# Building one-hot routing tables in four quarters with wide comparisons, sharing the group norm, and a shorter expert table

## The diff under test

- Group norm: ScalarE normalises two of the four images (`GN_DVE = 2`) with scale and a new bias `gshift`; VectorE does the other two. `norm_w` is made while VectorE would wait for the reciprocal root.
- Row tables: the 58 comparisons of 128 elements on VectorE and 6 on GpSimd become four comparisons of 128 x 16 elements on VectorE. They read `grid`, which ScalarE writes once into the space of `w2_sb`, and bf16 copies of the numbers; the innermost index runs over pairs, so the output is written with a stride of 128 elements. The factor n + 1 moves from `hot_row` to `hot_num`, as a further multiplication there.
- The tables come in four quarters, each with its own 16 matmuls (`invert`), set into the fold pipeline ahead of chunks 12, 16, 19 and 21. The load of w2 is issued after the grid's last use.
- The LayerNorm scale of `xt` moves to a later place in VectorE's order, after two products of the second pair of experts. `hot_row` of quarters 2 and 3 lies in the space of `xt` and waits for the stores of `hoods`.
- Expert table: one comparison, one reduction and one copy instead of nine dependent operations.
- Indices: four operations of the arithmetic fall away (a maximum, a reciprocal, a product and a rounding, with a copy in their place), and GpSimd's first gather waits for `src_idx` alone. Its three low parts (`split_low_of`) come after the first gather.

```diff
...
+HOT = 16
...
+        beyond = part(turn, at_scratch, [TILES, E - 1], 1)
+        expert_f = part(turn, at_scratch + TILES * (E - 1), [TILES], 1)
+        hot_rows_sb = [v.bitcast(BF16).rearrange("p (n r) -> p n r", r=128)
+                       for v in (arena[:, sq_at:sq_at + 64 * W], turn[:, 0:64 * W])]
+        def hot_row(q):
+            return hot_rows_sb[q // 2][:, q % 2 * HOT:(q % 2 + 1) * HOT, :]
+        grid = (w2_sb[:, :, :, :].rearrange("p e j c -> p (e j c)")[:, 0:128 * HOT // 2].bitcast(BF16)
+                .rearrange("p (r n) -> p r n", n=HOT))
...
-            sp.dma_start(w2_sb[:, :, :, :], w2).then_inc(ld["w2"], 16)
...
+            sp.wait_ge(grid_read, 1)
+            sp.dma_start(w2_sb[:, :, :, :], w2).then_inc(ld["w2"], 16)
...
-                if i == 1:
-                    pool.wait_ge(row_ready, 1)
-                    for h in range(TOP):
-                        for n in range((h + 1) * W - HOT_POOL, (h + 1) * W):
-                            last = pool.tensor_scalar(hot_row[:, n, :], cst_half(SLOT_ROW), row_no[:, n:n + 1], n + 1.0,
-                                                      ALU.is_equal, ALU.mult)
-                        last.then_inc(hot_pooled, 1)
...
+                if t == 0:
+                    for e in range(SPLIT_FIRST):
+                        split_low_of(e)
+            pool.wait_ge(index_ready, 2)
...
+            act.activation(grid[:, :, :], cst(SLOT_ROW).unsqueeze(2).to_broadcast([128, 128, HOT]), ACT.Copy).then_inc(grid_ready, 1)
+            act.wait_ge(gshift_ready, 1)
+            for q in range(GL):
+                at = slice(q * W // GL, (q + 1) * W // GL)
+                for b in range(GN_DVE, B):
+                    v = columns(x0_sb)[:, at, b * H:(b + 1) * H]
+                    last = act.activation(v, v, ACT.Identity, scale=grstd[:, 0, b:b + 1], bias=gshift[:, b:b + 1])
+                last.then_inc(gn_act, 1)
...
+            def invert(q):
+                pe.wait_ge(hot_ready, q + 1)
+                for n in range(HOT):
+                    last = mm(ps[:, 0, 0:2 * TILES], hot_row(q)[:, n, :], hot_num[:, n, :, :].rearrange("p v t -> p (v t)"),
+                              q == 0 and n == 0, q == INVERT - 1 and n == HOT - 1)
+                last.then_inc(slot_ready, 1)
...
+                if n == 0:
+                    dve.wait_ge(ld["const"], 2 * 16)
+                    dve.wait_ge(ld["gain"], 16)
+                    dve.wait_ge(ld["lnb"], 16)
+                    dve.tensor_copy(pair_half, cst(PAIR_NO)[:, 0:TOP * W])
+                    step(dve.tensor_tensor(norm_w[:, :, :], ident[0:CO, 0:CO].unsqueeze(1).to_broadcast([CO, E, CO]),
+                                       gain_sb[:, :].unsqueeze(2).to_broadcast([CO, E, CO]), ALU.mult))
+                    dve.tensor_copy(norm_w[0:C, :, C], lnb_sb[:, :]).then_inc(normw_ready, 1)
...
+                    dve.scalar_tensor_tensor(gshift[:, :], gmean[:, 0, :], -1.0, grstd[:, 0, :], ALU.mult, ALU.mult).then_inc(gshift_ready, 1)
                 for q in range(GL):
                     at = slice(q * W // GL, (q + 1) * W // GL)
-                    for b in range(B):
+                    for b in range(GN_DVE if n == 0 else B):
...
-            dve.wait_ge(tsd_out, 1)
-            step(dve.reciprocal(trstd[:, :], tsd[:, :]))
...
-            dve.tensor_tensor(xt[:, 1:W + 1, 0:C], xt[:, 1:W + 1, 0:C], trstd[:, :].unsqueeze(2).to_broadcast([P, W, C]),
-                              ALU.mult).then_inc(xt_ready, 1)
...
+            fold_pair(1, range(CHUNKS - 2))
+            dve.wait_ge(tsd_out, 1)
+            step(dve.reciprocal(trstd[:, :], tsd[:, :]))
...
+            dve.tensor_tensor(xt[:, 1:W + 1, 0:C], xt[:, 1:W + 1, 0:C], trstd[:, :].unsqueeze(2).to_broadcast([P, W, C]),
+                              ALU.mult).then_inc(xt_ready, 1)
...
+            def match(out, rows, numbers, q):
+                return dve.tensor_tensor(out.rearrange("p n r -> p r n"), grid[:, 0:rows, :],
+                                         numbers[:, q * HOT:(q + 1) * HOT].unsqueeze(1).to_broadcast([P, rows, HOT]), ALU.is_equal)
+            def hot_rows(q):
+                if q == INVERT // 2:
+                    dve.wait_ge(hoods_stored, 16 * HOOD_STORES)
+                match(hot_row(q), 128, row_half, q)
+            def hot_numbers(q):
+                if q:
+                    dve.wait_ge(slot_ready, q)
+                match(hot_num[:, :, 1, :], TILES, tile_half, q).then_inc(hot_tiled, 1)
+                dve.wait_ge(hot_tiled, q + 1)
+                dve.tensor_scalar(hot_num[:, :, 0, :], hot_num[:, :, 1, :], cst_col(PART_NO), None, ALU.mult)
+                dve.tensor_tensor(hot_num[:, :, 1, :], hot_num[:, :, 1, :],
+                                  pair_half[:, q * HOT:(q + 1) * HOT].unsqueeze(2).to_broadcast([P, HOT, TILES]), ALU.mult).then_inc(hot_ready, 1)
+            fold_pair(1, range(CHUNKS - 2, CHUNKS))
+            dve.wait_ge(grid_ready, 1)
+            hot_rows(0)
+            hot_numbers(0)
             fold_pair(2, range(CHUNKS - 2))
-            dve.wait_ge(k_halved, 1)
-            for h in range(TOP):
-                at = slice(h * W, (h + 1) * W)
-                for n in range(h * W, (h + 1) * W - HOT_POOL):
-                    dve.tensor_scalar(hot_row[:, n, :], cst_half(SLOT_ROW), row_no[:, n:n + 1], n + 1.0, ALU.is_equal, ALU.mult)
-                if h == 0:
-                    fold_pair(2, range(CHUNKS - 2, CHUNKS))
-                else:
-                    fold_pair(3, range(CHUNKS - 2))
-                if h:
-                    dve.wait_ge(slot_ready, h)
-                dve.tensor_tensor(hot_num[:, :, 1, :], cst(TILE_NO)[:, 0:TILES].unsqueeze(1).to_broadcast([P, W, TILES]),
-                                  tile_no[:, at].unsqueeze(2).to_broadcast([P, W, TILES]), ALU.is_equal).then_inc(hot_tiled, 1)
-                dve.wait_ge(hot_tiled, h + 1)
-                dve.tensor_scalar(hot_num[:, :, 0, :], hot_num[:, :, 1, :], cst_col(PART_NO), None, ALU.mult).then_inc(hot_ready, 1)
+            hot_rows(1)
+            hot_numbers(1)
+            fold_pair(2, range(CHUNKS - 2, CHUNKS))
+            fold_pair(3, range(CHUNKS - 4))
+            hot_rows(2)
+            hot_numbers(2)
+            fold_pair(3, range(CHUNKS - 4, CHUNKS - 2))
+            hot_rows(3)
+            hot_numbers(3)
+            dve.wait_ge(hot_ready, INVERT)
+            dve.sem_inc(grid_read, 1)
+            dve.tensor_tensor(beyond[:, :, :], cst(TILE_NO)[0:1, 0:TILES].unsqueeze(2).to_broadcast([1, TILES, E - 1]),
+                              run[0:1, 3, E:2 * E - 1].unsqueeze(1).to_broadcast([1, TILES, E - 1]), ALU.is_ge).then_inc(beyond_ready, 1)
             fold_pair(3, range(CHUNKS - 2, CHUNKS))
-            dve.tensor_scalar(tile_e[:, 0, :], cst(TILE_NO)[0:1, 0:TILES], run[0:1, 3, E:E + 1], None, ALU.is_ge).then_inc(tile_counts, 1)
-            for e in range(1, E):
-                dve.wait_ge(tile_counts, e)
-                dve.scalar_tensor_tensor(tile_e[:, e % 2, :], cst(TILE_NO)[0:1, 0:TILES], run[0:1, 3, E + e:E + e + 1],
-                                         tile_e[:, (e - 1) % 2, :], ALU.is_ge, ALU.add).then_inc(tile_counts, 1)
-            dve.wait_ge(tile_counts, E)
-            step(dve.tensor_scalar(expert[:, :], tile_e[:, (E - 1) % 2, :], E - 1.0, None, ALU.min))
-            dve.wait_ge(slot_ready, TOP)
+            dve.wait_ge(beyond_ready, 1)
+            step(dve.tensor_reduce(expert_f, beyond[:, :, :], AX.X, ALU.add))
+            step(dve.tensor_copy(expert[:, :], expert_f))
+            dve.wait_ge(slot_ready, INVERT)
             step(dve.tensor_copy(slot_n[:, :], ps[:, 0, TILES:2 * TILES]))
-            step(dve.tensor_scalar(slot_k[:, :], slot_n[:, :], 1.0, None, ALU.max))
-            step(dve.reciprocal(slot_k[:, :], slot_k[:, :]))
-            step(dve.tensor_tensor(slot_p[:, :], ps[:, 0, 0:TILES], slot_k[:, :], ALU.mult))
-            step(dve.tensor_scalar(slot_p[:, :], slot_p[:, :], ROUND, -ROUND, ALU.add, ALU.add))
-            step(dve.tensor_scalar(slot_f[:, :], slot_n[:, :], 0.5, None, ALU.is_ge))
+            dve.tensor_copy(slot_p[:, :], ps[:, 0, 0:TILES])
+            dve.tensor_scalar(slot_f[:, :], slot_n[:, :], 0.5, None, ALU.is_ge)
...
+            dve.tensor_scalar(src_idx[:, :], slot_s[:, :], 0.0, None, ALU.max).then_inc(index_ready, 1)
+            dve.wait_ge(index_ready, 1)
...
```

More of the change, by code:

```diff
@@ L213, in program @@
         wt = part(wt_whole, 0, [E, KC - KA, INNER])
-        spare, spare_whole = (E - 2) * 2 * KA * INNER, (E * KW - 2 * (KC - KA)) * INNER
+        spare = (E - 2) * 2 * KA * INNER
         k_sb = sb("k_sb", [128, (SORTING - SPECTRAL) * 128])
@@ L218, in program @@
         half = sb("half", [C, B])
+        gshift = sb("gshift", [C, B])
         x0_all = arena[:, spare:spare + TOK]
         x0_sb = x0_all[0:C, :]
-        hot_row = x0_all.bitcast(BF16).rearrange("p (n r) -> p n r", r=128)
```

(78 more changed lines are left out.)

## The computation

```python
def _gn(v, G=32, eps=1e-05):
    B_, C_, H_, W_ = v.shape
    g = v.reshape(B_, G, C_ // G, H_, W_)
    m = jnp.mean(g, axis=(2, 3, 4), keepdims=True)
    s = jnp.var(g, axis=(2, 3, 4), keepdims=True)
    return ((g - m) / jnp.sqrt(s + eps)).reshape(v.shape)

# x is (4, 96, 32, 32); E = 8 experts, INNER = 384, K = 2
def _expert(x, g, b, W1, B1, DW, BDW, W2, B2):
    mean = x.mean(axis=1, keepdims=True)
    var = x.var(axis=1, keepdims=True)
    xn = (x - mean) / jnp.sqrt(var + EPS) * g[None, :, None, None] + b[None, :, None, None]
    h = jnp.einsum('bchw,ic->bihw', xn, W1) + B1[None, :, None, None]
    h = conv3x3_depthwise(h, DW) + BDW[None, :, None, None]
    h = jax.nn.gelu(h, approximate=False)
    return jnp.einsum('bihw,ci->bchw', h, W2) + B2[None, :, None, None]

logits = jnp.einsum('bchw,ec->behw', x, wg) + bg[None, :, None, None]
vals, idx = jax.lax.top_k(softmax(logits), K)
# every position takes its two experts' outputs, weighted by vals / sum(vals)

x = x + moe(_gn(x))
x = x + spectral(_gn(x))
```

## Baseline

| | |
|---|---|
| device time, median of 3 | 575.94 us |
| profiled execution | 577.94 us, span 576.0 us |
| busy PE, PEld | 470.9 us (82%), 423.7 us (74%) |
| busy DVE, ACT, POOL | 406.0 us (70%), 197.6 us (34%), 232.0 us (40%) |
| chain that ended last | PE 68%, DVE 20%, DMA 4%, ACT 2%, POOL 2% |

### Profiler output for the unedited kernel

One profiled execution on the slowest core, in us unless ns is written; L12 is line 12 of the kernel. 1 busy time (PEld: TensorE's weight loads), 2 busy tenths in 40 slices (PEclk: granted clock), 3 DMA queues, 4 the chain that ended last, 5 costly groups with the idle time before them and its releaser, 6 DMA issues.

```text
span 576.0 us, 10033 instructions
## 1 busy us (share of the span) xinstructions
PE 470.9 (82%) x2704; PEld 423.7 (74%) x2705; DVE 406.0 (70%) x675; ACT 197.6 (34%) x475; POOL 232.0 (40%) x259
## 2 busy tenths in 40 slices
PE   0667767259999999999999999999999945297574
PEld 0666656159999999999999999999999933285442
DVE  4798899757777777777777777777777617838634
ACT  0145674313333333333333233323333206024254
POOL 0414735223444443443344334434443259925330
PEclk9997886769999999999999999999999986587779
DMA  8507700467777666555655666666665435000003
GB/s 220 171 0 165 167 2 2 118 168 215 207 205 207 200 194 203 199 198 194 200 199 199 199 199 199 199 199 199 200 198 170 120 121 215 1 1 0 0 1 110
DMA packets 58256, 85.89 MB, mean 149 GB/s; under 512 B 8388, under 2 KB 49476, under 8 KB 58006
## 3 DMA queue, kind: packets, MB, share of 16 engines
q1 hardware_dynamic: 49540, 50.29, 29.3%
q0 software_dynamic: 7952, 35.23, 20.0%
q10 hardware_dynamic: 738, 0.05, 0.1%
HBM read 42.84 MB, written 10.13 MB: 92 GB/s over the span
## 4 chain that ended last, share of the span: by engine, by line
PE 68%; DVE 20%; DMA 4%; issue 2%; POOL 2%; ACT 2%; SPq 1%; DVEq 0%; POOLq 0%
PE ps L848 62%; PE ps L975 4%; DVE arena L1320 3%; DMA k_early<-in_const 2%; DVE hood L1241 2%; DVE arena L1222 1%; DVE tile_e L1337 1%; DMA hood<-hood 1%; PE ps L910 1%; DVE stats L1195 1%; DVE arena L1327 1%; DVE tvar L1254 1%; PE ps L1162 1%; DMA hood<-hoods,src_idx 1%; DVE tail L1494 1%
## 5 line engine op out<-in xcount | busy, mean ns | idle before, releaser
L848 PE MATMUL ps<-wt_parts,hood_parts 128*128 x852 | 186.7, 355 | 15.6 <-DVE hood_parts L1423 15.6
L848 PEld LDWEIGHTS ps<-wt_parts,hood_parts 128*128 128x128 f32 x852 | 144.7, 191 | 16.7 <-issue 16.1
L571 POOL DMA_INDIRECT mixed<-loop_sb,dst_idx x71 | 70.1, 987 | 176.2 <-DVE loop_sb L1413 172.2
L1407 DVE STREAM_TRANSPOSE ps<-hood 128x896 f32<-128x896 f32 x71 | 130.5, 1838 | 13.7 <-DMA hood<-hood 8.6
L732 ACT ACTIVATE loop_sb<-ps 128x384 f32<-128x384 f32 x71 | 34.9, 491 | 223.6 <-PE ps L848 223.6
L1417 DVE COPY loop_sb<-ps 128x384 f32<-128x384 f32 x71 | 39.6, 558 | 67.5 <-PE ps L975 67.3
L848 PE MATMUL ps<-wt_high,hood_parts 128*128 x284 | 73.3, 339 | 0.0
L848 PEld LDWEIGHTS ps<-w_sb,loop_sb 128*128 128x128 f32 x426 | 58.5, 191 | 19.6 <-issue 1.0
L566 POOL DMA_INDIRECT hood<-hoods,src_idx x48 | 47.7, 994 | 35.7 <-DMA hood<-hood 16.6
L848 PE MATMUL ps<-w_sb,loop_sb 128*128 x426 | 57.2, 270 | 0.7 <-DVE loop_sb L1417 0.7
L848 PE MATMUL ps<-wt_whole,loop_sb 128*128 x142 | 57.3, 484 | 0.0
(11 more groups left out here) (241 smaller groups left out, 653.8 us busy)
## 6 DMA issues: line engine op xcount, KB each, us to landing
hood<-hood SPq DMA_DIRECT2D x192, 112.0 KB
hood<-loop_sb SPq DMA_DIRECT2D x92, 112.0 KB
hoods<-turn SPq DMA_DIRECT2D x4, 1164.0 KB, 17.0
tail<-mixed SPq DMA_DIRECT2D x8, 384.0 KB, 6.1
arena<-in_x SPq DMA_DIRECT2D x4, 384.0 KB, 6.9
w_sb<-in_w SPq DMA_DIRECT2D x1, 1152.0 KB, 15.0
hood<-in_x SPq DMA_DIRECT2D x1, 1152.0 KB, 7.0
out<-hood SPq DMA_DIRECT2D x6, 192.0 KB, 2.1
```

What stands on the lines that cost most here:

```text
L571: pool.indirect_dma_start(mixed[:, :], bass.IndirectOffsetOnAxis(ap=dst_idx[:, t:t + 1], axis=0), res[:, t % RING, :], None).then_inc(scat ...
L848: return pe.matmul(o, lhsT, rhs, start=first, stop=last, **more)
L1407: dve.transpose(turned.rearrange("p (k i t) -> p t k i", k=KC, t=QUART), quarters_sb[s % TURN].rearrange("p (t j k) -> p t k j", t=QUART, ...
```

## A guess before measuring

VectorE's chain ahead of the tile loop was taken as the bound; group norm 4.3, norm_w about 1, tables 8, expert table 6 and gather 3 gave 22 us, less 6 left 16: 575.9 - 16 = 560 us, range 554 to 568.

## Measured

Change in run time: +6.9%.

The kernel after took 616.68 us, the median of 4 runs (614.15 to 620.63), against 576.02 us of the kernel before: a ratio on record of 1.0688, 95% interval 1.0645 to 1.0732 (the two medians alone divide to 1.0706). It is 40.7 us slower. The profiled execution took 614.15 us, with a span of 612.3 us.

The account below looks back on a forecast made before the run.

Parts of the forecast that it names:

- What bounds the kernel there: Ahead of the tile loop: VectorE's chain from group norm to index lists bounds the kernel; shortening it brings the loop forward.
- The cost of the tables: Row and number tables on VectorE: saving 3 us at the slow rate, some 15 at the fast; 8 us taken.
- the slow bound: Row tables on VectorE: rate of the table comparison, 2508 ns for 2272 elements, putting four comparisons at 9.0 us.
- strided output as the way to a slower time: Table comparisons at half the slow rate or worse add 15 us, plus store waits: about 580 us; chance of slower 0.04.
- Group norm: Start of VectorE's chain: moving half of the group norm to ScalarE saves half of 8.6 us, 4.3 us.
- norm_w: In the group norm on VectorE: making it during a wait saves about 1 us.
- Expert table and gather: End of VectorE's chain: expert table saves 6 us; gather starting after src_idx, with less arithmetic, saves 3 us.
- What was taken off: Ahead of the loop: 6 us deducted for weight chunks, store waits, w2 load and second gather behind low parts.
- all 22: VectorE's chain ahead of the loop: 22 us, the summed savings before the deduction of 6 us.
- The wait for the stores: Third quarter of the tables: waits for neighbourhood stores that start later; one reason for the 6 us deduction.

## Looking back

### Why the prediction was wrong

The prediction was 560 us, 16 us faster; the kernel took 616.68 us, 40.7 us slower. The main cause is that the new comparisons write two-byte results with a large step between neighbouring writes. Eight comparisons took 61.7 us of VectorE's time. With them written side by side, and nothing else of the change undone, they took 16.3 us and the kernel 576.02 us, the time of the kernel before.

**What bounds the kernel there: right.** The prediction had VectorE's order of work set the start of the loop, and it did. The strided tables made it longer, and the first matmuls of the loop moved from 121.45 to 162.47 us, 41.0 us. The loop and what follows did not become slower: 449.8 us against 454.6.

**The cost of the tables: the step that failed.** The prediction bounded their cost by the rates of two operations of the kernel before, 2508 ns and 842 ns for 2272 elements, and both of those write side by side. Four row tables were put at 3.0 to 9.0 us and took 37.1; four number tables were put at about 5 us or less and took 24.6. The rate was 4.5 and 5.4 ns a result where the slow bound was 1.1 (of the 5.4 ns some is time in which GpSimd was also at work: the one number table that ran ahead of its products took 4.7). The same comparison by itself took 9.26 us with the writes 256 bytes apart and 1.23 us with them side by side, with the same reads. Writing only the two number tables of the kernel before in that way took them from 5.0 to 19.9 us and the kernel from 575.93 to 589.36 us. The prediction did name strided output as the way to a slower time, but with half the slow rate as its measure, 15 us, 580 us and a chance of 0.04. The measured rate was a quarter to a fifth of the slow one, not half, and since both rows that the rates came from write side by side, this outcome deserved a far larger chance.

On the reach of that step, the Trainium skill, page "Vector Engine (DVE) Microarchitecture Reference", section 5.2, has VectorE stream at full rate only in runs of at least two adjacent four-byte words, and gives 1.71 ns a column for an output that hops 4 KiB at every element and 2.50 to 2.51 ns for a step of 24 words. The four-byte comparison here, 3.60 us for 2048 or 1.76 ns each, is close to the first; two-byte results took 4.5 ns, and for those the measurement decides.

**The tables would not have given 8 us either.** Written side by side they still cost 27.8 us against 23.6 us before. The factor that moved to the number tables costs 5.3 us of its own, and the scaling 6.2 us instead of 1.7: one of its four operations took 0.53 us, the others, which ran while GpSimd made a product, 1.8 to 1.9 us each. Two of the eight comparisons, too, took longer than their like while GpSimd made a product (2.69 us instead of 1.34, and 2.69 instead of 2.29).

**Group norm: the gain came, but the 8.6 us were read wrongly.** The term was 4.3 us, half of 8.6. VectorE's eight operations took 2.7 us, 5.9 us less. In the kernel before, the median of its sixteen operations was 0.40 us, but one took 1.87 us, while GpSimd made its first products; so the 8.6 us held waits as well as work. In the kernel with the tables side by side GpSimd makes these products later, from 24.1 us on, and there two operations of the next step, the variances, took 1.9 and 1.6 us instead of 0.55. Of this and of norm_w, about 4 us arrived at the end of the variances, which finished at 35.3 us instead of 39.2; up to 1.5 us of that is luck, as the constants that the group norm waits for had landed at 14.64 us instead of 16.15.

**Expert table and gather: right in size, and the expert table in part by luck.** The expert table's comparison, reduction and copy take 0.67 + 0.65 + 0.18 = 1.5 us against about 7, and the first gather starts 0.3 us after `src_idx`. But in the kernel before, three of the seven like operations of the expert table took about 1.75 us each and the other four 0.29 us, in the very time in which GpSimd ran its three low parts (the chain that ended last, and GpSimd's timeline, each with start us, us):

```profile
93.83 1.77 DVE tile_e L1337
...
95.63 1.75 DVE tile_e L1337
...
97.40 1.75 DVE tile_e L1337
```

```profile
93.71 5.35 POOL L558 TENSOR_TENSOR whole_parts<-wt_whole,wt_high 128x768 fp32r<-128x768 f32 x3
```

So about 4.4 of the 6.4 us that the prediction read as the work of the expert table were this collision between the two engines. The change moved the low parts behind the first gather, and the collision went with them: one VectorE operation of 71 elements took 6.14 us, from 144.51 on, instead of 0.23, while GpSimd ran its low parts from 145.22 to 150.56 us.

**What was taken off: 6 us, where all 22 went.** With the tables written side by side the kernel took 576.02 us, so none of the 22 us was left. Its trace, against that of the kernel before, shows where they went (four pieces of its chain that ended last: start us, us, what):

```profile
59.68 22.59 DMA hoods<-turn
...
82.29 2.29 DVE turn L1334
...
116.62 1.79 DVE ps L1437
...
120.23 6.84 PE ps L871 x26
```

- The first table starts at 60.89 us instead of 65.62, 4.7 us sooner; about 2 us of this only because two products of the folds now come later.
- From there to the end of the last table it takes 36.2 us instead of 26.5. The tables are 4.2 us dearer, the two products add about 2 us, and VectorE sits idle for 3.7 us: 2.9 us for matmuls and transposes of TensorE and 0.8 us for the neighbourhood stores.
- From the last table to the finished `src_idx` it takes 4.4 us instead of 11.6, by the shorter expert table and arithmetic. So `src_idx` is done at 101.43 us instead of 103.73, and the first gather starts at 101.72 us instead of 106.09.
- The first transposition of gathered rows starts at 116.62 us instead of 117.85. In the kernel before VectorE waited for the rows there; now it comes to them without a wait, held up by the collision with the low parts, 5.9 us. The first matmul of the loop follows at 120.23 us instead of 121.45.

The wait for the stores was one of the reasons that the prediction gave, and it weighs more than its 0.8 us of idle time. The scale of xt, moved to a later place, was done at 55.7 us instead of 44.1, and the chain that ended last runs through the stores from 59.68 to 82.27 us, where the third row table starts. Two operations of 32 elements in that scale, now placed where GpSimd makes its products, took 1.70 us each instead of 0.19; this delay lies on that chain. VectorE work saved between 55.7 and 82.3 us could not have brought that table forward.

Putting the low parts ahead of the gather did not help: three operations took 1.74 us each, the gather waited 5.9 us, and the kernel took 578.96 us against 576.94. What the kernel would take with no collision at all stays open.

### What to carry to other kernels

Before several small VectorE operations are replaced by a wide one, look at the innermost step of its output. Here 2048 two-byte results took 1.23 us side by side, 2.41 us at a step of 4 bytes, 4.65 us at 8 and about 9 us from 16 bytes on, so the order of the loops alone costs up to 7.5 times; a rate may be carried over only from a row with the same width and step. If there is a choice, let the reads take the step (3.82 us, with an operand repeated along the inner index; 2.29 us with the repeat alone). Before a term is taken from the total of a group of operations, look at its median against its longest: here 8.6 us of group norm and 6.4 us of expert table held waits for GpSimd, which the change moved to other operations and did not remove. So when an operation is moved in one engine's order, look at what GpSimd runs at that time.

### What the runs showed of the hardware

- The price of a strided write doubles with each doubling of the step up to 16 bytes and is flat beyond: 1.23, 2.41, 4.65 and 9.22 us for steps of 2, 4, 8 and 16 bytes, then 8.70 to 9.26 us up to 256 bytes. In this run two-byte results cost 2.6 times as much as four-byte ones at the same 256 bytes (9.26 and 3.60 us), and a copy half as much as the two-operand comparison (4.72 and 9.26 us).
- The comparison ran at 0.6 ns a result with all operands two-byte and side by side (1.23 us for 2048), and at 1.1 ns (2.29 us) once an operand was repeated along the inner index. The Trainium skill, page "VectorE: DVE Perf Modes", section "What auto-detection actually checks", has two elements a cycle when every tensor is 16-bit with a step of 1; these two rows agree.
- A VectorE operation with two inputs in SBUF waits while GpSimd runs one that reads SBUF. In the kernel after, VectorE's timeline and GpSimd's side by side:

```profile
50.66 1.70 DVE L1306 TENSOR_TENSOR newton<-newton,tvar 128x32 f32<-128x32 f32 x1
50.66 1.65 POOL L554 TENSOR_TENSOR wef_late<-nat_sb,dw_sb 128x873 f32<-128x873 f32 x1
...
144.51 6.14 DVE L1390 SCALAR_TENSOR_TENSOR slot_s<-slot_p,slot_n 128x71 f32<-128x71 f32 x1
145.22 5.34 POOL L567 TENSOR_TENSOR whole_parts<-wt_whole,wt_high 128x768 fp32r<-128x768 f32 x3
```

The short operation ends within 0.1 us of the long one each time, and the trace books the wait as its busy time. It goes the other way round too: in this kernel GpSimd's copy of 128x1 elements, 0.18 us at other times, took 4.52 to 6.25 us five times while VectorE ran a comparison. The Trainium skill, page "SBUF — State Buffer", section "Who interferes with whom", states that a DVE instruction with two SBUF inputs contends with a GpSimd instruction that reads SBUF; these rows agree.
